# Bias columns of the key fold turned raw by TensorE and halved after the turn, with the logits of groups 2 and 3 moved in the order of work

## The diff under test

The two bias transposes of a group read the raw column `D` of `fold_raw`, broadcast to two equal columns, so that both rows of the result hold the same values. ScalarE copies them into a free corner of `fold_raw`, rounded and scaled by `row_sign` (+1 in row 0, -1 in row 1). VectorE then writes `bias_row`: turned value times `ident[0:2, 1:2]` (0 in row 0, 1 in row 1) plus that copy, which gives the high half in row 0 and the low rest in row 1. `split_bias` is gone from GpSimd. In the logits the matmul on `bias_row` comes last, and its wait stands right before it. The order of work of groups 2 and 3 is changed on TensorE, ScalarE and VectorE.

```diff
 # GpSimd
-            def split_bias(g):
-                pool.wait_ge(sem("fraw_done"), g + 1)
-                wait(pool, "wkt_mm", g - 1)
-                nc.gpsimd.tensor_copy(bias_col[:, g % 2, :, 0], fold_raw[:, g % 2, :, D]).then_inc(sem("bch_done"), 1)
-                pool.wait_ge(sem("bch_done"), g + 1)
-                nc.gpsimd.tensor_tensor(bias_col[:, g % 2, :, 1], fold_raw[:, g % 2, :, D], bias_col[:, g % 2, :, 0].bitcast(F32),
-                                        ALU.subtract).then_inc(sem("bcl_done"), 1)
...
-            split_bias(0)
             pool.wait_ge(sem("bo_in"), 16)
-            products(0); adds(0); products(1); adds(1, 0); split_bias(1); adds(1, 1); products(2); adds(2, 0); split_bias(2); adds(2, 1)
-            products(3); adds(3, 0); split_bias(3); adds(3, 1); split_rows(0); products(4); adds(4); split_bias(4); products(5); adds(5); products(6)
+            for g in range(NG):
+                products(g); adds(g)
+            split_rows(0); products(4); adds(4); products(5); adds(5); products(6)
 # TensorE
             def Tw(g):
                 pe.wait_ge(sem("fraw_done"), g + 1)
-                pe.wait_ge(sem("bcl_done"), g + 1)
                 for j in range(PAIRS):
-                    pe.transpose(ps[0:2, FOLD + j, GC:GC + P], bias_col[:, g % 2, j, :].bitcast(F32), ident[:])
+                    pe.transpose(ps[0:2, FOLD + j, GC:GC + P], fold_raw[:, g % 2, j, D:D + 1].broadcast_to([P, 2]), ident[:])
...
             def E(g):
                 pe.wait_ge(sem("hTh_done"), DC * (g // NG + 1))
                 pe.wait_ge(sem("wkl_done"), g + 1)
-                pe.wait_ge(sem("brow_done"), g + 1)
...
-                    mm(o, ones_r[:], by_t(bias_row[:, g % NG, :]), False, False)
                     pe.wait_ge(sem("hTl_done"), DC * (g // NG + 1))
                     for m in range(DC):
-                        ins = mm(o, hT_lo[:, m, rows], by_t(WK_hi[:, g % NG, m, :]), False, m == DC - 1)
+                        mm(o, hT_lo[:, m, rows], by_t(WK_hi[:, g % NG, m, :]), False, False)
+                    pe.wait_ge(sem("brow_done"), g + 1)
+                    ins = mm(o, ones_r[:], by_t(bias_row[:, g % NG, :]), False, True)
...
-            A(3); Gv(0); Tw(2); Tkv(3); C(3); Bk(3); E(2); Tw(3)
-            A(4); Ft(1); E(3); Tkv(4); Gv(1); Ft(2); Bk(4)
+            A(3); Tw(2); Gv(0); Tkv(3); E(2); C(3); Bk(3); Ft(1)
+            A(4); Tw(3); Gv(1); Tkv(4); E(3); Ft(2); Bk(4)
 # ScalarE
             def bias_out(g):
                 act.wait_ge(sem("wkt_mm"), g + 1)
-                wait(act, "logit_mm", g - NG + 1)
...
-                A_(bias_row[0:2, g % NG].rearrange("p (j t) -> p j t", t=P), ps[0:2, FOLD:FOLD + PAIRS, GC:GC + P], ACT.Copy
-                   ).then_inc(sem("brow_done"), 1)
+                A_(bias_high(g, F32R), ps[0:2, FOLD:FOLD + PAIRS, GC:GC + P], ACT.Copy,
+                   scale=row_sign[0:2]).then_inc(sem("bhigh_done"), 1)
...
-            kv_out(3); bias_out(2); wk_hi(2); vw_hi(3); fold_out(3); bias_out(3); wk_hi(3); exp(2)
-            kv_out(4); pt_hi(1); exp(3); pt_hi(2); fold_out(4)
+            kv_out(3); bias_out(2); wk_hi(2); vw_hi(3); exp(2); fold_out(3); pt_hi(1)
+            kv_out(4); bias_out(3); wk_hi(3); exp(3); pt_hi(2); fold_out(4)
 # VectorE
+            def bias_rows(g):
+                dve.wait_ge(sem("bhigh_done"), g + 1)
+                dve.wait_ge(sem("wkh_done"), g + 1)
+                wait(dve, "logit_mm", g - NG + 1)
...
+                V.scalar_tensor_tensor(bias_row[0:2, g % NG].rearrange("p (j t) -> p j t", t=P), ps[0:2, FOLD:FOLD + PAIRS, GC:GC + P],
+                                       ident[0:2, 1:2], bias_high(g, F32),
+                                       ALU.mult, ALU.add).then_inc(sem("brow_done"), 1)
...
-            kv_turned(3); wk_lo(2); vw_lo(3)
-            maxima(2); less_max(2); wk_lo(3); sums(2); weights(2); pt_lo(1)
-            maxima(3); less_max(3); kv_turned(4); sums(3); weights(3); pt_lo(2); pt_lo(3); wk_lo(4)
+            wk_lo(2); bias_rows(2); kv_turned(3)
+            maxima(2); less_max(2); vw_lo(3); sums(2); pt_lo(1); weights(2); wk_lo(3); bias_rows(3)
+            kv_turned(4); maxima(3); less_max(3); sums(3); weights(3); pt_lo(2); pt_lo(3); wk_lo(4); bias_rows(4)
```

More of the change, by code:

```diff
@@ L197, in build_program @@
         fold_raw = sb("fold_raw", [P, 2, PAIRS, QW], c=part1)
-        bias_col = sb("bias_col", [P, 2, PAIRS, 2], F32R, c=part1)
+        row_sign = sb("row_sign", [P, 1], c=part1)
         bias_row = sb("bias_row", [P, NG, GC], F32R, c=part1)
@@ L281, in build_program, with bias_high @@
         out_dram = out.rearrange("(t p) d -> p t d", p=P)
+        def bias_high(g, dt):
+            return fold_raw[0:2, g % 2, 0, 0:GC].bitcast(dt).rearrange("p (j t) -> p j t", t=P)
         def by_head(t):
@@ L391, in products, with adds @@
                                         ).then_inc(sem("bvw_done"), 1)
-            def adds(g, half=None):
+            def adds(g):
                 pool.wait_ge(sem("bvw_done"), g + 1)
-                for h in range(GH) if half is None else range(half * GH // 2, (half + 1) * GH // 2):
+                for h in range(GH):
                     wait(pool, "rowc_done", GH * g + h)
@@ L413, in _ @@
             root(0)
+            nc.gpsimd.tensor_scalar(row_sign[0:2], ident[0:2, 0:1], 2.0, -1.0, ALU.mult, ALU.add).then_inc(sem("sign_done"), 1)
             nc.gpsimd.memset(bias_row[:].bitcast(F32), 0.0).then_inc(sem("brow_zero"), 1)
             pool.wait_ge(sem("const_in"), 16)
-            split_bias(0)
             pool.wait_ge(sem("bo_in"), 16)
-            products(0); adds(0); products(1); adds(1, 0); split_bias(1); adds(1, 1); products(2); adds(2, 0); split_bias(2); adds(2, 1)
-            products(3); adds(3, 0); split_bias(3); adds(3, 1); split_rows(0); products(4); adds(4); split_bias(4); products(5); adds(5); products(6)
+            for g in range(NG):
+                products(g); adds(g)
+            split_rows(0); products(4); adds(4); products(5); adds(5); products(6)
             root(1)
-            split_bias(5)
             pool.wait_ge(sem("hTl_done"), DC * LAYERS)
-            adds(6); split_bias(6); products(7); adds(7); split_bias(7); split_rows(1)
+            adds(6); products(7); adds(7); split_rows(1)
             low_first(0); low_first(1); low_first(2)
@@ L957, in fold_out @@
                 wait(act, "wkt_mm", g - 1)
-                wait(act, "bcl_done", g - 1)
+                wait(act, "brow_done", g - 1)
                 A_(fold_raw[:, g % 2], ps[:, FOLD:FOLD + PAIRS, 0:QW], ACT.Copy).then_inc(sem("fraw_done"), 1)
@@ L962, in bias_out @@
                 act.wait_ge(sem("wkt_mm"), g + 1)
-                wait(act, "logit_mm", g - NG + 1)
                 if g == 0:
-                    act.wait_ge(sem("brow_zero"), 1)
-                A_(bias_row[0:2, g % NG].rearrange("p (j t) -> p j t", t=P), ps[0:2, FOLD:FOLD + PAIRS, GC:GC + P], ACT.Copy
-                   ).then_inc(sem("brow_done"), 1)
+                    act.wait_ge(sem("sign_done"), 1)
+                A_(bias_high(g, F32R), ps[0:2, FOLD:FOLD + PAIRS, GC:GC + P], ACT.Copy,
+                   scale=row_sign[0:2]).then_inc(sem("bhigh_done"), 1)
             def kv_out(g):
@@ L1137, in wk_lo @@
                                 ).then_inc(sem("wkl_done"), 1)
+            def bias_rows(g):
+                dve.wait_ge(sem("bhigh_done"), g + 1)
+                dve.wait_ge(sem("wkh_done"), g + 1)
+                wait(dve, "logit_mm", g - NG + 1)
+                if g == 0:
+                    dve.wait_ge(sem("ident_done"), 1)
+                    dve.wait_ge(sem("brow_zero"), 1)
+                V.scalar_tensor_tensor(bias_row[0:2, g % NG].rearrange("p (j t) -> p j t", t=P), ps[0:2, FOLD:FOLD + PAIRS, GC:GC + P],
+                                       ident[0:2, 1:2], bias_high(g, F32),
+                                       ALU.mult, ALU.add).then_inc(sem("brow_done"), 1)
             def vw_lo(g):
@@ L1227, in _ @@
             turned(0, TURN, "v", "kvt_mm", 1, vT, bvd[:], "vT_done")
-            wk_lo(0); vw_lo(0); maxima(0); kv_turned(1); less_max(0); sums(0); weights(0); vw_lo(1)
-            wk_lo(1); kv_turned(2); pt_lo(0); maxima(1); less_max(1); vw_lo(2); sums(1); weights(1)
-            kv_turned(3); wk_lo(2); vw_lo(3)
-            maxima(2); less_max(2); wk_lo(3); sums(2); weights(2); pt_lo(1)
-            maxima(3); less_max(3); kv_turned(4); sums(3); weights(3); pt_lo(2); pt_lo(3); wk_lo(4)
+            wk_lo(0); bias_rows(0); vw_lo(0); maxima(0); kv_turned(1); less_max(0); sums(0); weights(0); vw_lo(1)
+            wk_lo(1); bias_rows(1); kv_turned(2); pt_lo(0); maxima(1); less_max(1); vw_lo(2); sums(1); weights(1)
+            wk_lo(2); bias_rows(2); kv_turned(3)
+            maxima(2); less_max(2); vw_lo(3); sums(2); pt_lo(1); weights(2); wk_lo(3); bias_rows(3)
```

(7 more changed lines are left out.)

## The computation

```python
def _cross_attention(q_in, kv_in, wq, bq, wk, bk, wv, bv, wo, bo, bias_k, bias_v):
    qh = (q_in @ wq + bq).reshape(b, q_len, H, K)            # 256 queries, D = 256
    kh = concat([kv_in @ wk + bk, bias_k], axis=1)            # 64 context rows, then one bias row
    vh = concat([kv_in @ wv + bv, bias_v], axis=1)
    logits = einsum('bqhk,bthk->bhqt', qh, kh) / sqrt(K)
    ctx = einsum('bhqt,bthk->bqhk', softmax(logits), vh).reshape(b, q_len, H * K)
    return ctx @ wo + bo

for layer in (1, 2):
    x = x + _cross_attention(layer_norm(x), ctx, ctx, ...)
x = x + gelu(layer_norm(x) @ w_fc1 + b_fc1) @ w_fc2 + b_fc2
# then a second attention block over the context and x, and its MLP (untouched here)
```

## Where the time went without the edit

| | before |
|---|---|
| median of 3 runs | 164.61 us (164.25 to 165.45) |
| profiled execution: time, span | 164.62 us, 162.8 us |
| spans of the cores | 160.0 to 162.8 us |
| TensorE busy | 150.6 us (92%) |
| VectorE, ScalarE, GpSimd busy | 101.2, 88.5, 78.2 us |
| chain that ended last | TensorE 70%, ScalarE 7%, GpSimd 5%, DMA 5%, VectorE 3% |

### Profiler output for the unedited kernel

One profiled execution on the slowest core, in us unless ns is written; L12 is line 12 of the kernel. 1 busy time (PEld: TensorE's weight loads), 2 busy tenths in 40 slices (PEclk: granted clock), 3 DMA queues, 4 the chain that ended last, 5 costly groups with the idle time before them and its releaser, 6 DMA issues.

```text
span 162.8 us, 3040 instructions; the slowest of 8 cores (160.0 to 162.8 us)
## 1 busy us (share of the span) xinstructions
PE 150.6 (92%) x1119; PEld 115.2 (71%) x1121; DVE 101.2 (62%) x207; ACT 88.5 (54%) x166; POOL 78.2 (48%) x107
## 2 busy tenths in 40 slices
PE   6997985997999999999999999879998999989993
PEld 2354753866877876887979599759986675647993
DVE  0643182484499355898977976566988875224842
ACT  3154242243354418535788989954687668356620
POOL 5306648829695991896093684053998000020000
PEclk9999999699999999999999999999999999999999
DMA  4899999999999710997950000000000000000001
GB/s 89 265 295 343 329 319 338 346 306 340 342 344 282 261 45 14 302 296 223 379 211 0 0 0 4 0 0 0 0 0 6 0 0 4 2 0 0 4 0 64
DMA packets 6642, 23.43 MB, mean 144 GB/s; under 512 B 739, under 2 KB 1763, under 8 KB 5988
## 3 DMA queue, kind: packets, MB, share of 16 engines
q1 hardware_dynamic: 6484, 23.11, 43.0%
q10 hardware_dynamic: 144, 0.13, 0.2%
HBM read 22.98 MB, written 0.26 MB: 143 GB/s over the span
## 4 chain that ended last, share of the span: by engine, by line
PE 70%; ACT 7%; POOL 5%; DMA 5%; issue 5%; DVE 3%; SPq 3%; DVEq 0%; POOLq 0%
PE ps L487 60%; DMA rowc<-in_bo 5%; ACT Kst L1049 3%; POOL rowc L398 3%; PE ps L602 3%; POOL bvw L389 2%; ACT gT L1044 2%; PE ps L520 2%; SPq L305 2%; ACT Kst L1075 2%; PE ps L558 2%; PE ps L653 1%; PE ps L555 1%; PE ps L884 1%; DVE Qst L1340 1%
## 5 line engine op out<-in xcount | busy, mean ns | idle before, releaser
L398 POOL TENSOR_TENSOR rowc<-rowc,bvw 128x256 f32<-128x256 f32 x32 | 24.7, 772 | 5.9 <-DVE hT_lo L1211 3.7
L389 POOL TENSOR_TENSOR bvw<-ring,consts 128x1024 f32<-128x1024 f32 x8 | 15.1, 1892 | 4.6 <-DMA ring<-in_wo 4.1
L487 PE MATMUL ps<-ring,ctxT 128*64 128x256 f32 x128 | 16.6, 395 | 0.2 <-DMA ring<-in_wk 0.2
L357 POOL TENSOR_TENSOR rstd<-vareps,mhalf 128x1 f32<-128x1 f32 (+1 forms) x6 | 3.6, 610 | 26.2 <-DVE vareps L1361 20.0
L487 PE MATMUL ps<-warm 128*128 128x512 bf16 x43 | 13.3, 460 | 1.5 <-POOL warm L341 1.3
L1332 DVE TENSOR_REDUCE mx<-ps 128x2 fp32r<-128x640 f32 x16 | 13.0, 823 | 1.8 <-PE ps L487 1.4
L487 PEld LDWEIGHTS ps<-ring,ctxT 128*64 128x64 f32 x128 | 9.4, 139 | 5.4 <-issue 1.6
L1086 ACT ACTIVATE plat<-ps 128x512 f32<-128x512 f32 x16 | 8.7, 596 | 4.6 <-PE ps L487 4.6
L487 PEld LDWEIGHTS ps<-warm 128*128 128x128 bf16 x45 | 4.9, 114 | 8.1 <-issue 4.6
L487 PE MATMUL ps<-w_hi,gT_hi 128*128 128x256 f32 x32 | 9.3, 290 | 1.1 <-DVE gT_lo L1283 1.1
L487 PE MATMUL ps<-ring,vT 128*64 128x256 f32 x64 | 8.6, 388 | 1.6 <-issue 0.9
(11 more groups left out here) (194 smaller groups left out, 423.9 us busy)
## 6 DMA issues: line engine op xcount, KB each, us to landing
ring<-in_wq SPq DMA_DIRECT2D x8, 514.0 KB, 19.2
ring<-in_wk SPq DMA_DIRECT2D x8, 512.0 KB, 19.0
ring<-in_wv SPq DMA_DIRECT2D x8, 512.0 KB, 19.5
ring<-in_wo SPq DMA_DIRECT2D x8, 512.0 KB, 19.2
ring<-in_wmlp SPq DMA_DIRECT2D x4, 1024.0 KB, 13.5
l1w<-in_l1w SPq DMA_DIRECT2D x1, 1024.0 KB, 13.8
rows_bc<-in_rows SPq DMA_DIRECT2D x4, 128.0 KB, 12.8
x_sb<-in_x SPq DMA_DIRECT2D x1, 256.0 KB, 3.2
```

What stands on the lines that cost most here:

```text
L357: nc.gpsimd.tensor_tensor(rstd[:, tile], vareps[:, tile], mhalf[:].unsqueeze(1).broadcast_to([P, count, 1]), ALU.pow).then_inc(sem("rstd_d ...
L389: nc.gpsimd.tensor_tensor(bvw[:], wring(g, "o").rearrange("p (h d) -> p h d", d=D), const("biasv", g * GH, (g + 1) * GH).unsqueeze(2).broa ...
L398: nc.gpsimd.tensor_tensor(rowc[:, g // NG], rowc[:, g // NG], bvw[:, h], ALU.add).then_inc(sem("rowc_done"), 1)
L487: return pe.matmul(o, w, r, start=start, stop=stop, **k)
```

## On the chip

The edit cost 0.95% of the run time.

The changed kernel is slower: 166.05 us median (20 runs, 164.25 to 167.14) against 164.52 us for the kernel before in the same rounds (20 runs). The ratio is 1.0095, with a 95% interval of 1.0071 to 1.0118. The forecast was 161.2 us. In some executions of any of these kernels the cores of one die show a lower granted clock and take some per cent longer; the ratios leave these out.

A forecast was written before the change was run, and what follows sets the result against it. TensorE was taken to set the pace. Core 0 gains 2.0 + 1.4 + 0.9 - 0.5 = 3.8 us, core 1 1.8 + 0.9 - 0.5 = 2.2 us; the slowest span falls 3.4 us, giving 161.2 us, range 159.7 to 163.6.

The forecast's parts named there:

- TensorE sets the pace: From 27 us on TensorE is busy in nearly every slice; idling before about 40 us is made up only if the end moves.
- GpSimd's halving leaves TensorE's path: Transposes read the raw bias column, so TensorE's waits for GpSimd go: 2.0 us on core 0, 1.8 us on core 1.
- the wait of 0.89 us before the value fold of group 3 closes: TensorE's wait for the turned values, ready at 39.88 us, closes with the logits between them; 0.9 us on cores 0 and 1.
- The clock of core 0 comes back: Core 0's granted clock of 0.72 over 27 to 33 us recovers as the long wait goes, returning 12 matmuls, 1.4 us.
- VectorE's extra work costs 0.5 us: Eight more VectorE operations of about 0.4 us, with little slack in 70 to 80 us before the next softmax; charged 0.5 us.
- The slower case that was named: Freed time meets weight loads landing no sooner; VectorE's longer queue delays the last softmaxes; TensorE ends near 166 us; chance 0.06.

## Looking back

### Why the prediction was wrong

**The main cause.** The kernel got slower because layer 2, which the change does not reorder, grew from 30.0 to 31.7 us on every core (measured from TensorE's turns of norm 1 at its start to those of norm 2 at its end), while the 2.1 us that TensorE gained in layer 1 were lost before layer 1 ended. In the profiled executions the mean span of the cores rose by 2.0 us; the median time rose by 1.5 us.

**Where layer 2's 1.7 us come from.** VectorE's new bias operations shifted it against GpSimd, so that a cast of the mask's 64 numbers began 0.22 us behind a GpSimd multiply of 1.89 us instead of 0.49 us ahead of it, and took 1.7 us instead of 0.19 us on seven cores. With this cast alone moved to another place, layer 2 took 30.95 us and not 31.70 us. With the cast moved and GpSimd's root of norm 1 put first it took 30.88 us, and 30.13 us when groups 4 to 7 besides had their bias halved on GpSimd as before. So 0.75 us are the collision, 0.75 us the bias operations on VectorE (three of 0.46 us in the layer), and about 0.1 us was not separated. On core 2 TensorE waited for neither, but a fall of its clock made layer 2 as long there.

Point by point:

- *The step that failed: TensorE sets the pace, so idle time that it is spared before 40 us moves the end of the kernel.* The idle time was indeed saved: the key fold of group 4 was turned 2.1 us earlier. But the step took a busy engine for one that nothing else holds back. From that turn to the turns of norm 1 TensorE took 11.08 us, and 8.61 us before, since it overtook two things that it had been behind. First, the softmax of group 3, as the moved order leaves less matmul work between its logits and its turns: TensorE waited 0.6 to 2.0 us there. With the old order of groups 2 and 3 (root first, cast moved) that wait was gone and the interval was 8.55 us, but the key fold of group 4 was also turned 1.4 us later. So this part of the reordering brought next to nothing by the end of layer 1. Second, the root of norm 1, which stands behind GpSimd's product of group 6. That product began at 55.8 to 58.5 us, when its weights had landed, and no sooner than before the change (55.6 to 58.5 us). TensorE waited 0.6 to 1.9 us on six cores, and on none with the root put first, where the interval was 10.02 us. At the end of layer 1 the change was 0.4 us behind, in one profiled execution of each kernel.
- *GpSimd's halving leaves TensorE's path (waits of 2.0 us on core 0 and 1.8 us on core 1), and the wait of 0.89 us before the value fold of group 3 closes: right.* Neither wait is in the profile after.
- *The clock of core 0 comes back (1.4 us): right for 27 to 33 us, but not for the core.* These 6 us ran at full clock on all cores. The clock of core 0 fell at about 53 us instead, 1 us after the end of a wait of 1.9 us before the softmax turns of group 3, and that of core 2 at about 63 us, 1 us after the 1.9 us wait for norm 1. In the 16 compared runs of the changed kernel, 27 of 128 cores show a granted clock of 0.99 or less over the span, and in 12 of the runs such a core was the slowest. In the 47 compared runs of the kernel before in the rounds of the experiments it was 14 of 376 cores. So the falls became more frequent, not fewer.
- *VectorE's extra work costs 0.5 us: mis-sized.* Each operation was guessed at 0.4 us and takes 0.46 us. Together they cost 0.75 us, and the shift of VectorE against GpSimd added another 0.75 us through the cast. Nothing in the sum stood for the second.
- *The slower case that was named (freed time meets weights that land no sooner, VectorE's longer queue holds the last groups back, 166 us) came true in part.* VectorE's queue accounts for 0.75 us. The weights held TensorE through the root in GpSimd's order, and from 20 us on directly for no more than 0.3 us on any core. The collision and the wait before the softmax turns were not in it, so that its time agrees with the measured 166.05 us is in part luck. It had been given a chance of 0.06. The profile before had the signs: VectorE busy 9.40 of 10 us from 70 to 80 us, DMA at 0.98 or more of its share from 8 to 50 us on core 0, and on core 6 already a wait of 0.4 us for norm 1.

With the costs of layer 2 and of the root taken off (root first, cast moved, groups 4 to 7 halved on GpSimd) the kernel took 161.97 us, 1.0% less than the kernel before (ratio 0.9898, 0.9861 to 0.9935), of the 2.1% that were forecast. There TensorE still waits 1.1 us for GpSimd's halving of group 4.

### What to carry to other kernels

When an engine is to run ahead, look for what it has been just behind: for each later wait that is near zero in the profile, ask which in-order queue delivers it and what that queue itself waits for, above all a transfer. On an engine that is busy 94% of a stretch, new operations are not free (here 0.75 us for three of 0.46 us), and a shift of less than a microsecond can lay its other operations against long GpSimd instructions (here another 0.75 us). With eight cores, a wait near 2 us can be worth more than its length, since the slowest core decides and some cores pay a second time through the clock.

### What the runs showed of the hardware

- A 1x64 cast on VectorE takes 0.19 us alone, and 1.71 to 1.73 us when it starts some 0.22 us behind a 1.89 us GpSimd multiply; started 1.2 us behind it (core 2) it takes 0.71 us. A multiply of two SBUF operands goes from 0.69 to as much as 2.33 us (kernel with the cast moved, core 2), and an operation on 128x2 numbers from 0.17 to 1.66 us (changed kernel, core 5). The three long ones end 0.03 to 0.6 us behind GpSimd's instruction: even a far smaller instruction waits for the whole of the other.
- The granted clock fell to half for some 3.4 us after TensorE waits of 1.9 to 2.1 us on six cores of the profiles (one in the kernel before, two in the changed kernel, one in that with the cast moved, two in that with the root put first as well). It fell within about 1 us of the wait's end. It did not fall after waits of 2.0 us (changed kernel, core 7), 2.3 us (kernel with the cast moved, core 7) and 1.8 us (kernel before, core 1). What tells these apart stays open. Windows of core 0 of the changed kernel, behind its 1.9 us wait, TensorE alone (busy, count, clock, DMA share, GB/s):

```profile
52.00:54.00 2.00, 1.96 (x14) 0.77 1.04 309
54.00:56.00 2.00, 2.00 (x10) 0.50 0.95 304
56.00:58.00 2.00, 2.00 (x16) 0.88 0.84 289
```
